# A fused attention and expert kernel: output projection, residual and router exponent at other places of the beat

**Profile.** One profiled execution on the slowest core, in us unless ns is written; L12 is line 12 of the kernel. 1 busy time (PEld: TensorE's weight loads), 2 busy tenths in 40 slices (PEclk: granted clock), 3 DMA queues, 4 the chain that ended last, 5 costly groups with the idle time before them and its releaser, 6 DMA issues.

```text
span 486.0 us, 14196 instructions
## 1 busy us (share of the span) xinstructions
PE 383.8 (79%) x3904; PEld 279.9 (58%) x3904; DVE 315.5 (65%) x1102; ACT 264.3 (54%) x775; POOL 239.6 (49%) x318
## 2 busy tenths in 40 slices
PE   4789989988998899898984119999989998999100
PEld 2467666666776677676663117776757666767000
DVE  3266687788658878778787615565555555655097
ACT  4466654756356456556441326777766776767100
POOL 3453433765355546755524622665555555556400
PEclk9799995999569979889796558999999999999755
DMA  7999832544144321101001248988888888776399
GB/s 197 347 336 336 283 98 86 181 165 156 60 145 165 98 106 49 46 31 45 34 34 47 88 132 240 276 271 262 265 265 258 269 248 235 224 204 188 107 415 358
DMA packets 68141, 89.26 MB, mean 184 GB/s; under 512 B 10741, under 2 KB 60680, under 8 KB 67088
## 3 DMA queue, kind: packets, MB, share of 16 engines
q1 hardware_dynamic: 54944, 64.69, 44.0%
q0 software_dynamic: 7680, 16.93, 9.5%
q10 hardware_dynamic: 5488, 7.28, 4.1%
HBM read 57.07 MB, written 35.98 MB: 191 GB/s over the span
## 4 chain that ended last, share of the span: by engine, by line
PE 39%; issue 17%; DVE 17%; SPq 14%; DMA 5%; POOL 3%; ACT 3%; POOLq 1%; DVEq 0%; ACTq 0%
PE bank L1069 27%; SPq L381 8%; PE bank L1073 6%; PE bank L1101 5%; SPq L370 2%; DVE shared L776 2%; DMA shared<-rows_d 2%; SPq L286 2%; POOL rstd L424 2%; DVE gu_sb L1045 2%; DMA gu_sb<-res_d 1%; POOL rows_d L439 1%; DVE gu_sb L1053 1%; DVE gu_sb L1049 1%; PE bank L1257 1%
## 5 line engine op out<-in xcount | busy, mean ns | idle before, releaser
L1069 PE MATMUL bank<-shared 128*64 128x18 f32 (+2 forms) x2304 | 154.5, 302 | 2.1 <-DVE attn L862 1.0
L495 POOL DMA_INDIRECT res_d<-shared x96 | 94.2, 981 | 78.3 <-ACT shared L681 62.1
L1069 PEld LDWEIGHTS bank<-shared 128*64 128x64 f32 (+1 forms) x2304 | 108.8, 143 | 36.7 <-issue 25.6
L439 POOL DMA_INDIRECT rows_d<-rows,slot_i x64 | 63.2, 988 | 78.0 <-DVE slot_i L910 62.8
L1073 PE MATMUL bank<-const,shared 128*128 128x128 f32 x288 | 55.7, 306 | 32.0 <-DMA shared<-rows_d 20.8
L770 DVE TENSOR_REDUCE mx<-bank 128x8 f32<-128x512 f32 x64 | 43.8, 684 | 38.4 <-PE bank L1069 38.4
L1073 PEld LDWEIGHTS bank<-const,shared 128*128 128x128 f32 x288 | 33.1, 151 | 54.2 <-issue 47.2
L667 ACT COPY shared<-gu_sb 128x384 f32 x96 | 48.4, 507 | 28.2 <-DMA ids<-rows_d 13.0
L1011 DVE COPY shared<-bank 128x256 f32<-128x256 f32 x96 | 36.5, 420 | 40.7 <-PE bank L1073 40.7
L1023 DVE SCALAR_TENSOR_TENSOR hid<-bank,shared,silu 128x96 f32<-128x96 f32 x96 | 30.1, 314 | 38.5 <-ACT silu L674 37.7
L1069 PE MATMUL bank<-shared,hidT 96*64 96x256 f32 x384 | 50.3, 380 | 0.9 <-issue 0.5
(11 more groups left out here) (159 smaller groups left out, 582.3 us busy)
## 6 DMA issues: line engine op xcount, KB each, us to landing
shared<-in_w SPq DMA_DIRECT2D x192, 96.0 KB
rows_d<-blank SPq DMA_DIRECT2D x8, 1560.0 KB, 12.3
shared<-rows_d SPq DMA_DIRECT2D x48, 260.0 KB
gu_sb<-in_gu SPq DMA_DIRECT2D x8, 1536.0 KB
gu_sb<-res_d SPq DMA_DIRECT2D x8, 512.0 KB, 11.8
gu_sb<-res_d ACTq DMA_DIRECT2D x8, 512.0 KB, 12.4
out<-gu_sb ACTq DMA_DIRECT2D x8, 256.0 KB, 8.6
x_all<-in_x SPq DMA_DIRECT2D x1, 1792.0 KB, 10.2
```

Of the source, the lines that this page charges most:

```text
L439: g.indirect_dma_start(rows_d, bass.IndirectOffsetOnAxis(ap=slot_i[:, q, k:k + 1], axis=0), rows[:, q, k, :], None).then_inc(scattered[q], 16)
L495: g.indirect_dma_start(res_d, bass.IndirectOffsetOnAxis(ap=xb[:, u // 2, u % 2, COL_DEST:COL_DEST + 1].bitcast(I32), axis=0), yb[:, u % NB ...
L1069: return t.matmul(out, lhsT, rhs, start=start, stop=stop)
```

**Timings so far.**

- median of 3 runs: 487.94 us (486.87 to 488.58)
- the profiled execution: 487.83 us, span 486.0 us
- PE busy: 383.8 us (79%)
- DVE busy: 315.5 us (65%)
- ACT busy: 264.3 us (54%)
- POOL busy: 239.6 us (49%)
- mean granted TensorE clock: 0.871
- chain that ended last, by engine: PE 39%, issue 17%, DVE 17%, SPq 14%

**Task.**

```python
# x (32, 64, 256), context (32, 64, 128), positions (32, 64, 2); all float32
q = rope((layernorm(x) @ Wq).reshape(32, 64, 32, 8), pos)
k, v = split(ctx @ Wkv); k = rope(k.reshape(32, 64, 32, 8), pos)
w = softmax(einsum('bqhd,bkhd->bhqk', q, k) / sqrt(8))
x = x + einsum('bhqk,bkhd->bqhd', w, v).reshape(32, 64, 256) @ Wout + bout
h = layernorm(x)                       # 2048 tokens
p = softmax(h @ gate.T)                # 64 experts
top_v, top_i = top_k(p, 4); top_v /= clip(sum(top_v), 1e-12)
# each token: sum of its four experts' (silu(h @ w1g.T) * (h @ w1u.T)) @ w2.T, weighted
return x + experts(h, top_v, top_i)
```

**Patch.** TensorE no longer projects the attention's output (`wo_sb`, with the bias through `pick`) at the end of the beat in which it was transposed; the projection now runs in the next beat, between the scores of groups 0 and 1, and in the drain right after the last transposes of group 3. VectorE adds the residual after the first layer norm's statistics and the maximum of group 0, instead of first in its beat; the statistics of its result follow directly. ScalarE takes the router's exponent after one of the four masked copies of the keys, instead of after two.

```diff
--- before.py
+++ after.py
@@ -585,7 +585,7 @@
 
                     if not isinstance(i, int) or i >= 2:
                         act.wait_ge(s_done, 2 * GROUPS * (i - 1))
-                    kmask_part(i, p, range(0, 2))
+                    kmask_part(i, p, range(0, 1))
                 if "M" in on:
 
                     reached(act, chosen_ready, i - 3)
@@ -593,7 +593,7 @@
                     a.activation(expl[:], ps_c[:, 256:256 + EXPERTS], ACT.Exp, bias=nmx[:, 0:1],
                                  accum_out=esum[:, 0:1]).then_inc(expl_ready, 1)
                 if "A" in on:
-                    kmask_part(i, p, range(2, 3))
+                    kmask_part(i, p, range(1, 3))
                 if "V" in on:
                     act.wait_ge(aT_done, i - 1)
                     reached(act, wo_done, i - 2)
@@ -790,21 +790,20 @@
 
                 B, V, M, R, L = (x in on for x in "BVMRL")
                 q = 1 - p
+                if L:
+                    if isinstance(i, int) and i < 2:
+
+                        dve.wait_ge((second_in, rest_in)[i], 16)
+                    ch.after(v.bn_stats(stats[:, 0], x_tile(i + 1)))
+                if B:
+                    group_max(i - 1, 0)
                 if M:
 
                     dve.wait_ge(wo_done, i - 2)
                     v.tensor_tensor(x_tile(i + -3), ps_c[:, 256:512], x_tile(i + -3), ALU.add).then_inc(x2_ready, 1)
-                if L:
-                    if isinstance(i, int) and i < 2:
-
-                        dve.wait_ge((second_in, rest_in)[i], 16)
-                    ch.after(v.bn_stats(stats[:, 0], x_tile(i + 1)))
-                if M:
                     dve.wait_ge(x2_ready, i - 2)
                     alone(dve)
                     ch.after(v.bn_stats(stats[:, 1], x_tile(i + -3)))
-                if B:
-                    group_max(i - 1, 0)
                 both = slice(0 if L else 1, 2 if M else 1)
                 if L or M:
                     ch.sync()
@@ -1118,6 +1117,12 @@
                         if j == PPG - 1:
                             m.then_inc(av_done, 1)
 
+            def project_out(n):
+                pe.wait_ge(attnT_ready, n + 1)
+                for c in range(2):
+                    mm(ps_c[:, 256:512], attnT[:, c, :], wo_sb[:, c, :], start=c == 0, stop=False)
+                mm(ps_c[:, 256:512], pick[:], bout_sb[:], start=False).then_inc(wo_done, 1)
+
             def turn_x(i):
                 pe.wait_ge(xhat_ready, i + 1)
                 reached(pe, qT_ready, i)
@@ -1129,6 +1134,9 @@
                     turn(i - 2, 3)
                 if "B" in on:
                     scores(i - 1, q, 0)
+                if "M" in on:
+                    project_out(i - 3)
+                if "B" in on:
                     scores(i - 1, q, 1)
                 if "A" in on:
 
@@ -1184,12 +1192,6 @@
                     two_transposes(ps_q, q_rot).then_inc(qT_done, 1)
                 if "B" in on:
                     turn(i - 1, 2)
-                if "V" in on:
-                    pe.wait_ge(attnT_ready, i - 1)
-                    for c in range(2):
-                        mm(ps_c[:, 256:512], attnT[:, c, :], wo_sb[:, c, :], start=c == 0, stop=False)
-
-                    mm(ps_c[:, 256:512], pick[:], bout_sb[:], start=False).then_inc(wo_done, 1)
                 if "B" in on:
                     values(i - 1, q, 1)
                 if "L" in on:
@@ -1223,6 +1225,7 @@
 
             last = TILES - 1
             turn(last, 3)
+            project_out(last - 1)
             values(last, last % 2, 2)
             values(last, last % 2, 3)
             pe.wait_ge(x2_ready, last)
```

More of the change, by code:

```diff
@@ L792, in step @@
                 q = 1 - p
-                if M:
-                    dve.wait_ge(wo_done, i - 2)
-                    v.tensor_tensor(x_tile(i + -3), ps_c[:, 256:512], x_tile(i + -3), ALU.add).then_inc(x2_ready, 1)
                 if L:
@@ L801, in step @@
                     ch.after(v.bn_stats(stats[:, 0], x_tile(i + 1)))
+                if B:
+                    group_max(i - 1, 0)
                 if M:
+                    dve.wait_ge(wo_done, i - 2)
+                    v.tensor_tensor(x_tile(i + -3), ps_c[:, 256:512], x_tile(i + -3), ALU.add).then_inc(x2_ready, 1)
                     dve.wait_ge(x2_ready, i - 2)
```

**Estimate beforehand.** The loop through VectorE and GpSimd bounds beats with scatters, TensorE three or four others. Minus 1.0 us (exponent), minus 0.5 us (waits), plus 1.0 us (later variance) gave about minus 0.5 us: 487.4 us, between 484.3 and 490.6 us.

**Outcome.** Change in run time: -1.2%.

The ratio of the changed kernel's time to that of the kernel before is 0.9884, with a 95% interval of 0.9842 to 0.9926; it takes the fast runs of each kernel alone, which are those within 1.5% of its fastest and 6 of the changed kernel's 18. That is 3.6 to 7.7 us less of 486 us, where the forecast was about 0.5 us. Over all 18 runs of each there is no gain: the changed kernel took 475.45 to 497.93 us with a median of 485.35 us, the kernel before 481.02 to 489.22 us with a median of 484.02 us. The changed kernel's times go with the clock that TensorE was granted: executions of up to 480.79 us had a mean of 0.907 to 0.923 of full speed, the others, from 485.08 us, had 0.878 to 0.898.

What follows compares the result with a forecast made beforehand.

Steps and rivals of the forecast that it cites:

- the loop through shift, chosen experts, ranks and slots: Attention and routing beats: the loop from GpSimd's scatter and power through VectorE's routing back to the scatter; no member changes place.
- VectorE's saved waits at the beat's start: VectorE's projection waits, 6.0 us in 7 beats, go; slack of about 1.0 us swallows most, leaving minus 0.5 us.
- the quarter of a microsecond estimated: Residual directly ahead of its statistics and later projection delay VectorE's variance by a quarter of a microsecond, inside the slack.
- the router's exponent behind one masked key copy: Takes about 0.45 us from TensorE's 0.53 us wait before attention's transposes; about 1 us over three or four TensorE-set beats.
- the later variance: VectorE's variance comes later, costing plus 1.0 us in the beats that TensorE sets and the drain.
- the drain 0.1 us: The drain should change by 0.1 us or so.

**Why the prediction was wrong.**

**The main cause of the outcome, as far as the runs show it, is a coincidence of VectorE and GpSimd that the change happened to loosen.** A beat is counted here from the slots of one tile, with which its routing ends, to those of the next. In the kernel before, ScalarE copied the keys early, so GpSimd began to rotate them 0.05 us ahead of VectorE's shift of the layer norms (two elements per partition), and the shift (0.16 us alone) took 0.61 to 0.93 us in the beats that the scatters set. With the projection ahead of the key product the key copy comes about 1 us later (3.20 to 3.54 us after the slots instead of 2.2 to 2.4), and in every second beat the shift goes first. The change was not made for this: that it loosened the meeting is luck. Two beats at full clock fell from 29.60 to 28.70 us. With one wait added to the kernel before, so that the rotation starts behind the shift, and nothing else of the change, two beats took 28.03 us and the kernel was 2.3% faster (1.6 to 3.0%), more than the 1.2% (0.7 to 1.6%) of the change. The shorter beats explain a part of that 1.2%; the rest goes with TensorE's clock and was not separated (below).

**The step that failed: the forecast took the loop through shift, chosen experts, ranks and slots as fixed ("None of these change place"), and its sum has no term for a shorter beat.** The places did stay, but the durations did not: two beats became 0.90 us shorter. The shift's row showed 0.62 us for two elements, beside a var of the same size at 0.17 us, and it was read as what the instruction costs. It was a wait for GpSimd that the profile counts as busy time. The order of a loop's members was checked; what runs beside each of them, and whether the change shifts that, was not.

**That VectorE's saved waits at the beat's start are swallowed by slack: right, where the scatters set the beat.** VectorE's order alone, with the projection where it was, gave full-clock beats of 14.78 us against 14.80 us. In such beats of the changed kernel the power that follows the scatters on GpSimd still starts 3.23 to 3.27 us after the slots, as before (3.21 to 3.24 us). The variance ahead of it starts 2.49 to 2.92 us after the slots, instead of 2.02 to 2.53 us, which is more than the quarter of a microsecond estimated but still inside the slack.

**That the router's exponent behind one masked key copy gives about 1 us: wrong in sign where it was measured.** TensorE's wait for it did fall, from 0.53 to 0.25 us. But the next copy of the keys out of PSUM then comes 0.13 us sooner, in time to start the rotation ahead of the shift in every second beat. With the exponent put back behind two copies, two beats took 28.30 us instead of 28.70. What it gives in the beats that TensorE sets, for which the 1 us was forecast, no run shows by itself.

**That the later variance costs 1.0 us in the beats which TensorE sets and the drain, and the drain 0.1 us: too small.** Ahead of the scatters, three successive stretches from key copy to key copy at full clock took 12.87, 13.16 and 13.61 us, against 11.76, 12.61 and 13.70 us before: 1.6 us more. VectorE's new order alone, with the projection where it was, made the last two of them 13.77 and 14.86 us. In the drain VectorE waits 1.87 us for the projection, in a place where it waited for nothing:

```profile
254.17 0.42 DVE L920 TENSOR_TENSOR x_all<-bank,x_all 128x256 f32<-128x256 f32 x1 [1.87 <-PE bank L1068]
```

**The sum, as an estimate.** Twelve beats at 0.45 us are minus 5.4 us, and that is the most, as not all of them are at full clock or set by the scatters; the beats ahead of the scatters are plus 1.6 us and the drain up to plus 1.9 us. That leaves 1.9 to 3.8 us of the 3.6 to 7.7 us measured. In the profiled execution of the changed kernel even that was gone: its 12 beats took 4.4 us less, its first slots came 2.1 us later and the time behind the 12 beats was 2.4 us longer, so its span was 486.1 us against 486.0 us. It had a granted clock of 0.892; the executions that show the gain had 0.907 to 0.923, and those of the kernel before, in the round where they are on record, 0.866 to 0.884. The gain thus shows only together with a higher granted clock, and whether the change brings that clock about is open. For the kernel before with the rotation behind the shift it is another matter: it took 473.73 us at 0.888, where the kernel before took 485.61 to 486.06 us at 0.884. Of the time of the 12 beats from the first slots, TensorE was granted half clock in this much, one profiled execution each:

| kernel | 12 beats, us | of them at 1.2 GHz, us |
|---|---|---|
| before | 187.8 | 51.2 |
| changed | 183.4 | 31.9 |
| before, rotation behind the shift | 174.1 | 33.3 |
| changed, rotation behind the shift | 169.4 | 8.3 |
| changed, exponent back | 171.5 | 10.8 |
| before, VectorE's order alone | 206.5 | 95.6 |

In full-clock beats that the scatters set TensorE was busy 12.3 to 12.5 us of 14.8 in the kernel before and with VectorE's order alone, 12.3 to 12.4 us of 13.9 to 14.1 in the kernel before with the rotation behind the shift, and 13.2 to 13.6 us of 14.0 to 14.7 in the changed kernel. The kernels with the fuller beats had less time at half clock in these profiles; as the changed kernel's own executions differ from 0.878 to 0.923, one of each says no more than the direction. The Trainium skill, "TensorE: Matmul & The Clock Gate", section "What's actually happening", says that the slow clock is the default and that activity releases it; the table agrees in that direction. Why VectorE's order alone lost more clock than the kernel before, at the same busy time, was not found, and no run here held the clock fixed to part its share from that of the beats.

**What to carry to other kernels.**

When a VectorE instruction on a handful of elements shows 0.6 us in one beat and 0.16 us in another, look at what GpSimd began just ahead of it: here an end that fell on GpSimd's end was a wait, and it was counted as busy. Before summing the waits that a reorder removes, list the small instructions of the critical loop with their shortest and their usual duration, and ask which engine's start the reorder shifts against them. Where the loop's member and the long work of GpSimd are released by the same event, order them by a semaphore; here that one line was worth more than the three moves.

**What the runs showed of the hardware.**

The shift's line in the kernel before gives the spread in one row (min, median and max ns over all beats):

```profile
L834 DVE SCALAR_TENSOR_TENSOR shift<-mv,rstd x17: 159/561/932, 9.7 to 244.7; 128x2 f32<-128x2 f32 x12, 128x1 f32<-128x1 f32 x5
```

In the changed kernel with the rotation behind the shift the same row reads:

```profile
L834 DVE SCALAR_TENSOR_TENSOR shift<-mv,rstd x17: 159/160/164, 10.6 to 226.4; 128x2 f32<-128x2 f32 x12, 128x1 f32<-128x1 f32 x5
```

And in the changed kernel as it stands:

```profile
L833 DVE SCALAR_TENSOR_TENSOR shift<-mv,rstd x17: 159/163/1280, 10.4 to 240.5; 128x2 f32<-128x2 f32 x12, 128x1 f32<-128x1 f32 x5
```

A VectorE instruction can be held for several successive GpSimd instructions, not only for the one that was running: 0.92 to 0.93 us, to the end of the second product, in three beats of the kernel before, and 1.28 us, to the end of the third, in one beat of the changed kernel. Casts are held too: the cast of the four indices took 0.70 us beside GpSimd's sum in one beat of the kernel before, and 0.16 us alone. `opens`, 0.18 us alone, took 0.42 us and ended together with GpSimd's issue of a scatter (at 152.47 us) in the changed kernel's long beat. And a start that differs by 0.07 us decided which engine went first, and with it 0.4 us of every two beats.
